# Block 0 alone: the x half of the input projection first, in three PSUM banks, and the z half after the parameter projection

**Profiler page.** One profiled execution on the slowest core, in us unless ns is written; L12 is line 12 of the kernel. 1 busy time (PEld: TensorE's weight loads), 2 busy tenths in 40 slices (PEclk: granted clock), 3 DMA queues, 4 the chain that ended last, 5 costly groups with the idle time before them and its releaser, 6 DMA issues. The chain is left out here.

```text
span 4306.1 us, 37432 instructions
## 1 busy us (share of the span) xinstructions
PE 3860.0 (90%) x9104; PEld 1630.8 (38%) x9104; DVE 4042.1 (94%) x3181; ACT 3121.8 (72%) x6935; POOL 3511.5 (82%) x2595
## 2 busy tenths in 40 slices
PE   5788998989999898998989989898998989999787
PEld 2233433434344343433434334343433434344333
DVE  2599999999999999999999999999999999999997
ACT  4677777777777777777777777777777777777564
POOL 2488888888888888888888888888988888888796
PEclk8899999999999999999999999999999999999999
DMA  2303013131211313013131211213112131211200
GB/s 76 116 28 111 32 37 105 43 111 32 84 59 47 101 40 110 34 37 103 44 111 32 85 56 49 101 40 109 34 37 103 44 111 32 80 61 44 91 15 15
DMA packets 126155, 279.93 MB, mean 65 GB/s; under 512 B 23392, under 2 KB 23392, under 8 KB 125936
## 3 DMA queue, kind: packets, MB, share of 16 engines
q1 hardware_dynamic: 125936, 277.54, 19.6%
HBM read 242.85 MB, written 34.64 MB: 64 GB/s over the span
## 5 line engine op out<-in xcount | busy, mean ns | idle before, releaser
L542 POOL TENSOR_TENSOR bx<-u,b_all 128x1024 f32<-128x1024 f32 x1024 | 2416.8, 2364 | 385.6 <-DVE hs L1277 355.4
L1277 DVE TENSOR_TENSOR_SCAN hs<-hs,bx 128x1024 f32<-128x1024 f32 x1024 | 2343.3, 2288 | 48.2 <-POOL bx L542 28.4
L982 PE MATMUL ys<-prod,ident 128*128 128x512 f32 x3712 | 1803.9, 616 | 267.3 <-DVE prod L1254 259.9
L750 ACT ACTIVATE hs<-dt,neg_a 128x512 f32<-128x512 f32 x2048 | 1331.8, 682 | 33.1
L1254 DVE TENSOR_TENSOR prod<-hs,c_all 128x1024 f32<-128x1024 f32 x1024 | 1245.2, 1216 | 15.9
L982 PEld LDWEIGHTS ys<-prod,ident 128*128 128x128 f32 x3712 | 689.2, 194 | 1224.3 <-issue 712.3
L746 ACT ACTIVATE states<-hs 128x2 f32<-128x2 f32 x1022 | 173.4, 170 | 944.4 <-DVE prod L1254 943.5
L945 PE MATMUL xb<-xnT,w_in 128*128 128x512 f32 x1024 | 466.6, 598 | 6.7 <-DVE xc_shared L1182 3.2
L945 PE MATMUL pre_bank<-xnT,w_in 128*128 128x512 f32 x1024 | 462.3, 594 | 3.1 <-DVE xc_shared L1182 0.6
L945 PE MATMUL post_bank<-w_out,zs 128*128 128x512 f32 x960 | 431.6, 592 | 0.0
L945 PEld LDWEIGHTS xb<-xnT,w_in 128*128 128x128 f32 x1024 | 192.6, 191 | 266.2 <-issue 244.9
(11 more groups left out here) (194 smaller groups left out, 3688.5 us busy)
## 6 DMA issues: line engine op xcount, KB each, us to landing
w_in<-in_L_attn_W_in SPq DMA_DIRECT2D x256, 256.0 KB, 2.6
b_all<-params_d SPq DMA_DIRECT2D x128, 512.0 KB, 5.8
c_all<-params_d SPq DMA_DIRECT2D x128, 512.0 KB, 5.1
pre_x<-in_L_attn_x SPq DMA_DIRECT2D x64, 256.0 KB, 2.9
skip_d<-pre_l SPq DMA_DIRECT2D x64, 256.0 KB, 2.0
post_x<-skip_d SPq DMA_DIRECT2D x62, 256.0 KB, 2.8
out_dram<-post_x SPq DMA_DIRECT2D x62, 256.0 KB, 2.0
dt_raw<-params_d SPq DMA_DIRECT2D x16, 256.0 KB, 3.3
```

The costliest lines, as they stand in the source:

```text
L542: pool.tensor_tensor(bx[:, (m + 1) % 2, :, :], u[:, k % 2, :].rearrange("p (o t) -> p o t", o=1).to_broadcast((P, 2, BT)), b_all[:, 2 * q: ...
L750: act.activation(hs[:, n % RING, h, :], dt[:, k % 2, :], ACT.Exp, scale=neg_a[:, k, 2 * q + h:2 * q + h + 1]).then_inc(decay_ready, 1)
L982: ins = pe.matmul(ys[:, :], ident[:, :], prod[:, pair % PRODS, h, :], start=False, stop=i == PAIRS - 1 and (added or h == 1))
L1277: dve.tensor_tensor_scan(hs[:, m % RING, :, :].rearrange("p h t -> p (h t)"), hs[:, m % RING, :, :].rearrange("p h t -> p (h t)"), bx[:, m ...
```

**Starting point.**

| | before |
|---|---|
| time, median of 3 runs | 4308.59 us (4307.27 to 4308.69) |
| the profiled execution: its time, its span | 4307.89 us, 4306.1 us |
| VectorE busy | 4042.1 us (94%) |
| TensorE busy | 3860.0 us (90%) |
| GpSimd busy | 3511.5 us (82%) |
| ScalarE busy | 3121.8 us (72%) |
| busy tenths of VectorE, 40 slices of the span | 2599999999999999999999999999999999999997 |
| busy tenths of TensorE | 5788998989999898998989989898998989999787 |

**Computes.**

```
x = x + 0.5 * ffn(layernorm(x))                  # fp6-rounded 512x512 product, plus bias
h = layernorm(x);  xn = rmsnorm(h) * norm_w
xp, z = split(xn @ W_in)                         # 2 x 1024 channels
xc = silu(causal_depthwise_conv(xp, 4 taps))
dt_raw, B, C = split(xc @ W_x)                   # 1 + 16 + 16 columns
dt = softplus(dt_raw * w_dt + b_dt)
s_t = exp(dt * A) * s_(t-1) + dt * B_t * xc_t    # 16 states for each of 1024 channels
y = (sum_n C * s + xc * D) * silu(z)
x = x + h + y @ W_out
x = x + 0.5 * ffn(layernorm(x))
```

**Patch.** It touches block 0 alone. The fills of block 0 are reordered: eight x fills, round robin in three banks (the ys bank is the third), with two convolution rows (the second lies in u); then one SiLU batch for all eight x chunks at slot 49, and all of the parameter projection at slot 53. The z fills follow it: four in slots 54 to 59 ahead of the first scan, into the scan's own banks hs, and four in slots 10, 13, 17 and 20 of the scan of block 0, into post_bank. SiLU of z chunks 0 to 3 moves to slot 6 of that scan; chunks 4 to 7 keep their place at slot 29. Block 0's normed input and its W_in tiles lie in zs[1] and prod, which are not yet in use; twelve of the 16 tiles are loaded at once at slot 0 of block -1, the last four as the first four x fills end. The loads of the parameter pairs above 2 wait for slot 62. Blocks 1 to 15 keep their order. The core of the diff:

```diff
+FIRST_WEIGHTS = 12
+FIRST_BANKS = 3
+FIRST_SILU = {49: tuple(f"x{c}" for c in range(CH))}
+FIRST_PROJ, FIRST_LOADS = 53, 62
+FIRST_Z = [(-1, 54), (-1, 56), (-1, 58), (-1, 59), (0, 10), (0, 13), (0, 17), (0, 20)]
+FIRST_Z_EVAC = [(-1, 58), (-1, 60), (-1, 63), (-1, 63), (0, 11), (0, 14), (0, 18), (0, 21)]
+FIRST_Z_SILU = {6: ("y0", "y1", "y2", "y3")}
...
+        first_xnT = zs[1][:, 0:KM, :]
+        first_w = [v.rearrange("p (k c) -> p k c", c=P) for v in [zs[1][:, KM + i, :] for i in range(KM)]
+                   + [prod[:, i // 2, i % 2, :] for i in range(2 * PRODS)]]
+        first_conv = u[:, :, :].rearrange("p a t -> p (a t)")[:, 0:BT + DCONV - 1]
+
+        first_z_bank = [hs[:, i // 2, i % 2, :] for i in range(CH // 2)] + [post.bank[:, :]] * (CH // 2)
...
+        def conv_row(nb, c):
+
+            return first_conv if nb == 0 and c % 2 else conv_in[:, :]
+
+        def in_bank(c, nb=1):
+
+            if nb == 0:
+                return (xb, pre.bank, ys)[c % FIRST_BANKS]
             return pre.bank if c % 2 else xb
...
+                    late = FIRST_LOADS if nb == 0 and q > 2 else 0
+                    if m == max(late, LOAD_SLOT + max(q, 1)):
                         wait(sp, bx_ready, nb * SLOTS - PAIRS + q + 1)
                         sp.dma_start(b_all[:, 2 * q:2 * q + 2, :], pair_of_rows(1, q)).then_inc(b_loaded[q], 16)
-                    if m == LOAD_SLOT + 2 + q:
+                    if m == max(late, LOAD_SLOT + 2 + q):
                         c_load(nb, q)
...
+            def first_weights(b, m):
+
+                for f in range(2 * CH):
+                    if (b, m) != ((-1, 0) if f < FIRST_WEIGHTS else (-1, IN_SLOT[KM] + 1)):
+                        continue
+                    if f == 0:
+                        sp.wait_ge(set_dve, SET_READY)
+                    if f >= FIRST_WEIGHTS:
+                        sp.wait_ge(in_proj, f - FIRST_WEIGHTS + 1)
+                    sp.dma_start(first_w[f % FIRST_WEIGHTS], w_in_d[f]).then_inc(first_w_loaded[f % FIRST_WEIGHTS], 16)
...
+                if b < 1:
+                    first_weights(b, m)
...
+                if n < RING:
+                    act.wait_ge(z_evacuated, 2 * n + 2)
...
+                for c in (i for i in range(CH) if (b, m) == FIRST_Z_EVAC[i]):
+                    act.wait_ge(in_proj, CH + c + 1)
+                    act.activation(zs[0][:, c, :], first_z_bank[c], ACT.Copy).then_inc(z_evacuated, 1)
+                batch = (FIRST_SILU if b < 0 else SILU).get(m, ()) + (FIRST_Z_SILU.get(m, ()) if b == 0 else ())
+                todo = [w for w in batch if (scan if w[0] == "y" else pre_on)]
...
+                if kind == "x" and c > 1 and nb == 0:
+                    wait(pe, conv_dve, (c - FIRST_BANKS + 1) * CONV_STEPS)
+                elif kind == "x" and c > 1:
                     pe.wait_ge(z_evacuated, nb * CH + c - 1)
...
+            def first_fill(f, bank):
+
+                pe.wait_ge(first_w_loaded[f % FIRST_WEIGHTS], (f // FIRST_WEIGHTS + 1) * 16)
+                products(bank, lambda kk: first_w[f % FIRST_WEIGHTS][:, kk, :], lambda kk: first_xnT[:, kk, :], KM,
+                         0, 1, in_proj)
...
+                    if m != first or nb == 0 and kind == "z":
...
+                    elif nb == 0:
+                        pe.wait_ge(xnT_ready, TILES)
+                        first_fill(c, in_bank(c, nb)[:, :])
...
+                    if m == (PROJ_SLOT[c] if nb else FIRST_PROJ):
...
+                if (b, m) in FIRST_Z:
+                    c = FIRST_Z.index((b, m))
+                    if c == CH // 2:
+                        pe.wait_ge(params_ready, 1)
+                    elif c > CH // 2:
+                        pe.wait_ge(z_evacuated, c)
+                    first_fill(CH + c, first_z_bank[c])
```

More of the change, by code:

```diff
@@ L105, in pre_fills, with turn @@
     return sorted(f)
+def turn(nb, i):
+    return i if nb == 0 else IN_TURN[i]
 class Ffn:
@@ L233, in build @@
         w_in_loaded = [sem(f"w_in_loaded{i}") for i in range(2)]
+        first_w_loaded = [sem(f"first_w_loaded{i}") for i in range(FIRST_WEIGHTS)]
         params_stored = sem("params_stored")
@@ L309, in xc_free @@
             return g - (1 if c < SHARED else 2) * CH + 1
-        def in_bank(c):
+        def conv_row(nb, c):
[3 more added lines that the diff above has]
+                return (xb, pre.bank, ys)[c % FIRST_BANKS]
             return pre.bank if c % 2 else xb
@@ L374, in pre_part @@
                     sp.dma_start(skip_d[nb % SKIPS, j], pre.l[:, :]).then_inc(skip_stored, 16)
-                for f in range(2 * CH):
+                for f in range(2 * CH if nb else 0):
                     if m == (W_SLOT[f] if f < 2 else sorted(IN_SLOT)[f - 2] + 1):
@@ L378, in pre_part @@
                             wait(sp, mid.act, (nb + 1) * TILES * MID_ACT)
-                        wait(sp, in_proj, nb * 2 * CH + f - 1)
+                        if nb > 1 or f > 1:
+                            wait(sp, in_proj, nb * 2 * CH + f - 1)
                         sp.dma_start(w_in[f % 2][:, :, :], w_in_d[IN_TURN.index(f)]).then_inc(w_in_loaded[f % 2], 16)
@@ L397, in pre_part @@
                 for q in range(PAIRS):
-                    if m == LOAD_SLOT + max(q, 1):
+                    late = FIRST_LOADS if nb == 0 and q > 2 else 0
+                    if m == max(late, LOAD_SLOT + max(q, 1)):
                         wait(sp, bx_ready, nb * SLOTS - PAIRS + q + 1)
                         sp.dma_start(b_all[:, 2 * q:2 * q + 2, :], pair_of_rows(1, q)).then_inc(b_loaded[q], 16)
-                    if m == LOAD_SLOT + 2 + q:
+                    if m == max(late, LOAD_SLOT + 2 + q):
                         c_load(nb, q)
+            def first_weights(b, m):
[7 more added lines that the diff above has]
+                    sp.dma_start(first_w[f % FIRST_WEIGHTS], w_in_d[f]).then_inc(first_w_loaded[f % FIRST_WEIGHTS], 16)
             def pair_of_rows(first, q):
@@ L806, in pre_part @@
                     act.wait_ge(trans2, nb * TILES + j + 1)
-                    wait(act, in_proj, nb * 2 * CH)
+                    if nb > 1:
+                        act.wait_ge(in_proj, nb * 2 * CH)
                     for kk in range(KM):
-                        ins = act.activation(xnT[:, kk, j * P:(j + 1) * P], xb[:, kk * P:(kk + 1) * P],
+                        ins = act.activation((xnT if nb else first_xnT)[:, kk, j * P:(j + 1) * P], xb[:, kk * P:(kk + 1) * P],
                                              ACT.Copy, scale=norm_w[:, kk:kk + 1])
@@ L812, in pre_part @@
                 for c in range(CH):
-                    g, bank = nb * CH + c, in_bank(c)
+                    g, bank, row = nb * CH + c, in_bank(c, nb), conv_row(nb, c)
                     if m == IN_SLOT[c] + IN_EVAC:
[L815 to L818, removed]
+                        act.wait_ge(in_proj, nb * 2 * CH + turn(nb, c) + 1)
+                        wait(act, conv_dve, (g - (nb == 0)) * CONV_STEPS)
+                        act.activation(row[:, 0:DCONV - 1], tails[:, par, c, :], ACT.Copy).then_inc(tail_act, 1)
+                        act.activation(row[:, DCONV - 1:], bank[:, :], ACT.Copy).then_inc(tail_act, 1)
                         act.wait_ge(tail_act, 3 * g + 1)
@@ L826, in pre_part @@
                     g = nb * CH + c
-                    if m == IN_SLOT[CH + c] + Z_EVAC:
+                    if nb and m == IN_SLOT[CH + c] + Z_EVAC:
                         act.wait_ge(in_proj, nb * 2 * CH + IN_TURN[CH + c] + 1)
@@ L855, in slot @@
                     pre_part(*part)
-                todo = [w for w in SILU.get(m, ()) if (scan if w[0] == "y" else pre_on)]
+                for c in (i for i in range(CH) if (b, m) == FIRST_Z_EVAC[i]):
[3 more added lines that the diff above has]
+                todo = [w for w in batch if (scan if w[0] == "y" else pre_on)]
                 for w in todo:
@@ L955, in bank_read @@
                 _, kind, c = fill
-                if kind == "x" and c > 1:
+                if kind == "x" and c > 1 and nb == 0:
+                    wait(pe, conv_dve, (c - FIRST_BANKS + 1) * CONV_STEPS)
+                elif kind == "x" and c > 1:
                     pe.wait_ge(z_evacuated, nb * CH + c - 1)
@@ L965, in bank_read @@
                     pe.wait_ge(xnT_ready, nb * TILES + c)
+                elif kind != "x" and kind != "ffn" and nb == 1:
+                    pe.wait_ge(conv_dve, CH * CONV_STEPS)
                 elif kind != "x" and kind != "ffn":
@@ L988, in pre_part @@
                     first, kind, c = fill
-                    if m != first:
+                    if m != first or nb == 0 and kind == "z":
                         continue
@@ L1000, in pre_part @@
                         transposes(xb, mid.xn, trans2)
+                    elif nb == 0:
+                        pe.wait_ge(xnT_ready, TILES)
+                        first_fill(c, in_bank(c, nb)[:, :])
                     else:
```

(11 more changed lines are left out.)

**Predicted.** Block 0's first half was taken to bound the kernel before the first scan, VectorE afterwards. About 26 us saved ahead of the parameter copy, less delays of 3, 2 and 2 to 3 us, left about 19 us: 4289 us, range 4280 to 4299.

**After the run.** Change in run time: -0.52%.

The kernel takes 4285.92 us after the change (median of 4 runs, 4285.01 to 4286.63) against 4308.29 us before it (4 runs): ratio 0.9948, 95% interval 0.9936 to 0.996, so 22.4 us less. The prediction was 4289 us, in 4280 to 4299.

The account below looks back on a forecast made before the run.

Parts of the forecast that it names:

- Eight fills on the path, 31.3 us, TensorE not waiting for the convolution: Block 0 before the parameter copy: eight fills remain, 6.08 us for the cold first, seven of 3.60; three banks, two rows prevent waits.
- About 44 us from first fill to copy: Block 0's prologue: fills, about 4 us behind the last, SiLU, projection and copy take about 44 us, 26 less than before.
- the projection's 16 matmuls, 7.2 us: Block 0's parameter projection on TensorE: 16 matmuls of 0.45 us each chase SiLU, 7.2 us together.
- The last x tile's load waits behind 3 MB of weights, 3 us: Before the first fill: twelve weight tiles queued ahead of the last x tile's load delay it by 3 us.
- Z fills in TensorE's queue ahead of VectorE's dt, 2 us: Between copy and first scan: four z fills and the next block's first feed-forward product delay VectorE's dt addition by 2 us.
- Four z fills and a SiLU batch in the scan, 2 to 3 us of stalls: Block 0's scan: four z fills (14.4 us) and a SiLU batch of about 5 us cost 2 to 3 us of stalls.
- The forecast's way to a slower kernel: X tile waits 7 us, fills stall the scan 14.4, SiLU adds 5 beside 2: 28 us against 26, about 4311; slower 0.03.
- the givebacks: Losses against the 26 us saved: x tile delay 3 us, dt delay 2 us, scan stalls 2 to 3 us.

**Why the prediction was right, and where its terms were off.**

The kernel became 22.4 us faster (4308.29 to 4285.92 us) because the eight z fills of block 0 (the matmuls of the z half of its input projection, 3.43 us each) no longer stand between its normed input and its parameter projection. With the z fills put back ahead of the projection, and everything else of the change kept, the kernel took 4306.12 us against 4307.57 for the kernel before: the 1.45 us that were left lie within the noise. With the order kept and the third bank and second convolution row taken away, it took 4289.31 us: they are worth 3 to 4 us.

**The sum.** In the profiled executions (the parameter copy takes the 33 projected rows out of PSUM; a gate is y times silu(z), one for each channel chunk):

| stretch | before | after | gained |
|---|---|---|---|
| start to the first x fill | 75.85 | 78.08 | -2.23 |
| first x fill to the end of the parameter copy | 70.30 | 44.64 | 25.66 |
| end of the copy to the first scan | 18.48 | 18.53 | -0.05 |
| lead at the first scan | | | 23.38 |
| lead at the first gate of block 0 | | | 22.63 |
| lead at the last gate of block 15 | | | 21.84 |

Of the 25.66 us, 20.55 is the order of the z fills and 2.96 the banks and the row, by the runs that put each back alone; the remaining 2.15 (one SiLU batch for four, the early weights) was not taken apart. That the order gives 20.55 and not the 27.5 us of eight fills has its reason in the projection: with the fills ahead of it, TensorE did not idle 4.44 us before it, and its first half took 3.62 us in place of 5.87.

**"Eight fills on the path, 31.3 us, TensorE not waiting for the convolution": right.** They took 30.27 us, at 3.43 us a start and no wait. With two banks and one row a fill started every 4.0 us.

**"About 44 us from first fill to copy": right, 44.64, with two errors that partly cancel.** The fills were 1 us shorter than summed, the part behind them 2.1 us longer: 14.37 us where 12.3 had been added up. The step that was mis-sized is "the projection's 16 matmuls, 7.2 us": they took 9.3, because TensorE had idled 4.44 us ahead of them. The granted clock over the first half was 0.59 of full, and it took 5.87 us; over the second half 1.00 and 3.60. When one z fill was put into the idle time the first half took 3.62 us at a granted clock of 1.00.

**"The last x tile's load waits behind 3 MB of weights, 3 us": too large.** ScalarE waited 0.20 us for it, and 0.51, 0.67 and 1.77 us in the three other kernels that load the weights as early. The 2.23 us by which the first fill came later have mostly another source: the first three feed-forward products took 6.61, 5.41 and 6.38 us against 5.17, 4.74 and 6.20 before, 2.29 us in all, and the first of them (granted clock 0.56 against 0.71) ran from 29.6 us, while the first weight tile was queued at 40.4. In the kernel with one z fill put into the idle time, which is the same up to there, they took 5.11, 4.72 and 5.80 us and the first fill started at 75.78, as early as in the kernel before. So most of that loss isn't the change's, and that it came near the 3 us put down for the load is luck.

**"Z fills in TensorE's queue ahead of VectorE's dt, 2 us": not there in the sum, but close.** Copy to first scan took 18.53 us, before 18.48. VectorE did wait, 0.49 us, for the next block's feed-forward product behind two z fills, and a shorter addition (1.16 us against 1.73) made up for it. When the copy came 2.01 us earlier, with one z fill put into the idle time, that wait was 2.21 us and the stretch 20.28: there most of the term's 2 us was to be seen.

**"Four z fills and a SiLU batch in the scan, 2 to 3 us of stalls": half right.** The fills cost nothing: the lead was 22.63 us at the first gate and 22.64 at the third, with three of the four between them, and with no z fill in the scan VectorE took the same 57.98 us from the one to the other. The SiLU batch does stall: two table loads of 1.28 us and 2.19 us of SiLU hold up a pair of decays, and VectorE waits 1.56 us for them. Another 2.34 us there are a wait behind the store of an x tile, which the prediction didn't have. As the kernel before had its own idle time there (4.28 us against 4.92, 3.01 of it behind the load of an x tile), the net loss by the first gate is 0.75.

The forecast's way to a slower kernel needed the x tile to wait 7 us and the four fills to stall the scan for all their 14.4; neither came. Together the givebacks were put at 7 to 8 us; the 2.23 ahead of the first fill, the 0.75 up to the first gate and 0.8 between there and the last make under 4, which is why the time came 3 us below the point.

**What to carry to other kernels.**

In a prologue that nothing hides, list what the first steady-state instruction really needs, and move every other piece of the same stage behind it: here half of a projection left the path, four fills into the wait for the parameters and four into the first scan, and the fills cost VectorE nothing in the scan. Look for the price not at the engine that gets the work but at the in-order neighbours: 1.56 us of stall came from a SiLU batch on ScalarE, none from the four fills on TensorE. When one wait on the path gets shorter, look for the one right behind it: a copy 2.01 us earlier moved the first scan by 0.26. A bulk load put early takes its place in front of some later small transfer; check which one before moving it, since twelve weight tiles moved by five slots no longer met a load but a store, and ScalarE then waited 5.73 us.

**What the runs showed of the hardware.**

An idle stretch of 4.44 us before the projection cost 2.25 us, at a granted clock of 0.59 (part 1.2 GHz, part 2.4 GHz); a fill placed there kept the clock at 1.00. With two banks and with the weights later, where TensorE idled 4.74 and 4.44 us, the same eight matmuls took 5.32 us at 0.67, so the price was 1.7 to 2.25 us. The Trainium skill, "TensorE: Matmul & The Clock Gate", Part 1 (The HAM clock gate), says that the array drops to half its rate when idle and gets it back by being busy; the trace agrees, 5.87 us against 3.62 for the same eight matmuls.

The same page and part of the Trainium skill says that how many matmuls run slow differs between runs of one kernel. The traces agree: the first feed-forward product, the same instructions ahead of the first place where the six kernels differ, took 5.11 to 6.78 us in the six profiled executions, and the first x fill of the changed kernel started at 78.08 us, that of the kernel with one z fill in the idle time, the same up to there, at 75.78. Differences of 2 us in such a prologue are read from one stretch to the next, not from the end.

Work put into TensorE's free time in the scan cost less than its length: three fills of 3.43 us raised its busy time between two gates from 44.74 to 49.61 us, as the granted clock there went from 0.91 to 1.00. With no z fill in the scan, but the rest of the change in place, it was 44.69 us at 0.90.
